# Last layer's weight parts: loaded in one run, or one piece behind every second weight step

### What is the reference?

```python
# layer 0: shared base weight plus low-rank updates weighted by cond
x = x + x @ W_base.T + b_base + 2.0 * sum_e cond[:, e] * ((x @ As[e].T) @ Bs[e].T)
# layer 1: top 2 of 8 experts by softmax of cond, plus a shared expert; 256 -> 1024 -> 256
x = x + sum_{e in top2} w_e * (gelu(x @ gate[e]) * (x @ up[e])) @ down[e] + shared(x)
# layer 2: the one expert of argmax cond, with biases; 256 -> 512 -> 256
x = x + (silu(x @ W_up.T + b_up) * (x @ W_gate.T + b_gate)) @ W_down.T + b_down
# layer 3: each batch's weight is mixed from 8 masked weights
w_bot = einsum('bg,got->bot', cond, weight * mask)
x = x + einsum('bnt,bot->bno', x, w_bot) + bias
```

### What was edited?

The loop over iterations 1 to 3 is unrolled in SyncE's program, and behind the weight loads of steps 1, 3, 5 and 7 of each of them one piece of `parts` is issued: row band 0 in iteration 1, band 1 in iteration 2, band 2 in iteration 3. The four pieces of band 3 are issued behind the last load of the phase and ahead of the first four loads of layer 2. The same 16 pieces are moved, and the wait in front of `build_columns` is the same. Nothing changes on the other engines.

```diff
--- before.py
+++ after.py
@@ -45,6 +45,7 @@
 LEVELS = 3
 N_TOP1 = (NB + NE * (BLK - 1)) // BLK
 SLOTS2 = N_TOP1 * BLK
+
 assert N_WIDE == N_PAIR + 1 and N_WIDE % 2 == 1 and N_FOUR % 2 == 0 and N_TOP1 % 2 == 0
 assert I1 == 4 * STEPH and H2 == 2 * STEPH
 assert RAWS == I1 // STEPH
@@ -72,6 +73,7 @@
 PIECE_STEPS = 5
 PARTS = 3
 PART_OF_KIND = (0, 1, 2, 2)
+assert N_FOUR // 2 == len(PART_OF_KIND) and RAWS == QUARTERS
 
 
 def wait(eng, sem, value):
@@ -1283,7 +1285,7 @@
     with nc.Block() as block:
         @block.sync
         def _(sp):
-            def load(it, first=0):
+            def load(it, first=0, behind=()):
 
                 for s in range(first, spi):
                     t = it * spi + s
@@ -1294,19 +1296,24 @@
                     wait(sp, s_wlo, t - RAWS + 1)
                     wait(sp, s_dlo, t - RAWS + 1)
                     load_step(sp, mem, wts, s_raw, e, s % spb, s % RAWS)
-
+                    if behind and s % 2 == 1:
+                        load_parts(*behind[s // 2])
+
+            def load_parts(kind, q):
+
+                rows = slice(q * ROWP, (q + 1) * ROWP)
+                dst = mem["parts"][kind * ROWP:(kind + 1) * ROWP,
+                                   q * (COL3 // QUARTERS):(q + 1) * (COL3 // QUARTERS)]
+                sp.dma_start(dst.rearrange("r (c x) -> r c x", x=STAGE),
+                             parts_of[:, PART_OF_KIND[kind], rows].rearrange("c r x -> r c x"))\
+                    .then_inc(s_parts, 16)
 
             if layer == 1:
                 load(0, first=RAWS)
-                for kind, part in enumerate(PART_OF_KIND):
-                    for q in range(QUARTERS):
-                        rows = slice(q * ROWP, (q + 1) * ROWP)
-                        dst = mem["parts"][kind * ROWP:(kind + 1) * ROWP,
-                                           q * (COL3 // QUARTERS):(q + 1) * (COL3 // QUARTERS)]
-                        sp.dma_start(dst.rearrange("r (c x) -> r c x", x=STAGE),
-                                     parts_of[:, part, rows].rearrange("c r x -> r c x")).then_inc(s_parts, 16)
-                with sp.Fori(1, n_it) as i:
-                    load(i)
+                for it in range(1, n_it):
+                    load(it, behind=[(it - 1, q) for q in range(QUARTERS)])
+                for q in range(QUARTERS):
+                    load_parts(len(PART_OF_KIND) - 1, q)
             else:
                 sp.dma_start(btab, d["btab"]).then_inc(s_btab, 16)
                 with sp.Fori(1, n_it) as i:
```

### Where does the old version spend its time?

The page is one execution under the profiler, slowest core; times in us unless marked ns, Lnnn a source line. Parts: engine busy times, 40 slices in busy tenths (PEclk is TensorE's granted clock), DMA queues, the critical chain, the costliest instruction groups (busy, mean ns, idle before and its releaser), DMA issues. The chain is left out here.

```text
span 1274.2 us, 27922 instructions
## 1 busy us (share of the span) xinstructions
PE 1203.7 (94%) x8180; PEld 1059.9 (83%) x8180; DVE 887.2 (70%) x1352; ACT 709.7 (56%) x1185; POOL 479.0 (38%) x780
## 2 busy tenths in 40 slices
PE   6969999999999999999999999678998999999898
PEld 5958888888888888888888888578998999999787
DVE  6746677767766677677667767346876898888575
ACT  2435555555555555555555555235665877777353
POOL 5532333334323432343234312221322567667222
PEclk8989999999999999999999999898999999999999
DMA  5122444444444444444444444295554355543122
GB/s 152 54 99 77 161 162 154 156 162 163 154 156 163 163 154 156 163 163 154 156 163 163 153 157 166 70 219 180 191 179 146 125 178 193 172 173 124 26 49 68
DMA packets 57122, 185.29 MB, mean 145 GB/s; under 512 B 6368, under 2 KB 29152, under 8 KB 57056
## 3 DMA queue, kind: packets, MB, share of 16 engines
q1 hardware_dynamic: 57056, 184.45, 43.4%
HBM read 177.09 MB, written 7.34 MB: 145 GB/s over the span
## 5 line engine op out<-in xcount | busy, mean ns | idle before, releaser
L663 PE MATMUL bank<-xg,whl 128*128 128x256 f32 (+1 forms) x896 | 288.6, 322 | 22.1 <-POOL xg L1352 10.5
L665 PE MATMUL bank<-xg,whl 128*128 128x256 f32 (+1 forms) x896 | 286.8, 320 | 0.0
L664 PE MATMUL bank<-xg,whl 128*128 128x256 f32 (+1 forms) x896 | 286.7, 320 | 0.0
L663 PE MATMUL bank<-ahl,whl 128*128 128x256 f32 (+1 forms) x608 | 208.8, 343 | 24.1 <-DVE ahl L1603 18.4
L665 PE MATMUL bank<-ahl,whl 128*128 128x256 f32 (+1 forms) x608 | 202.8, 334 | 0.0
L663 PEld LDWEIGHTS bank<-xg,whl 128*128 128x128 f32 x896 | 170.9, 191 | 38.0 <-POOL xg L1352 10.7
L664 PE MATMUL bank<-ahl,whl 128*128 128x256 f32 (+1 forms) x608 | 202.5, 333 | 0.0
L664 PEld LDWEIGHTS bank<-xg,whl 128*128 128x128 f32 x896 | 171.2, 191 | 13.3
L665 PEld LDWEIGHTS bank<-xg,whl 128*128 128x128 f32 x896 | 171.0, 191 | 13.2
L1045 ACT ACTIVATE ahl<-bank 128x512 fp32r<-128x512 f32 x136 | 81.7, 601 | 157.1 <-DVE bank L1127 157.1
L882 POOL TENSOR_TENSOR acc<-acc,y 128x128 f32 x168 | 104.5, 622 | 152.9 <-DVE y L1174 56.7
(11 more groups left out here) (191 smaller groups left out, 2664.1 us busy)
## 6 DMA issues: line engine op xcount, KB each, us to landing
raw<-in_w SPq DMA_DIRECT2D x208, 768.0 KB, 4.4
acc<-in_x SPq DMA_DIRECT2D x8, 512.0 KB, 3.6
parts<-w_parts SPq DMA_DIRECT2D x16, 256.0 KB, 5.8
out<-gel SPq DMA_DIRECT2D x24, 128.0 KB, 2.4
stage<-in_weight SPq DMA_DIRECT2D x16, 128.0 KB, 3.9
stage<-in_mask SPq DMA_DIRECT2D x16, 128.0 KB, 4.0
w_parts<-stage SPq DMA_DIRECT2D x32, 64.0 KB, 3.6
w_parts<-last SPq DMA_DIRECT2D x16, 64.0 KB, 3.7
```

Source lines behind the costliest of these rows:

```text
L663: mm(out, w_lo, x_hi, start=start, stop=False, **kw)
L664: mm(out, w_hi, x_lo, start=False, stop=False, **kw)
L665: return mm(out, w_hi, x_hi, start=False, stop=stop, **kw)
```

### What were the times without the change?

| | |
|---|---|
| time, median of 3 runs | 1275.96 us (1272.55 to 1276.07) |
| profiled execution: its own time, its span | 1275.96 us, 1274.2 us |
| granted TensorE clock, mean | 0.979 |
| PE busy | 1203.7 us (94%) |
| DVE busy | 887.2 us (70%) |
| ACT busy | 709.7 us (56%) |
| POOL busy | 479.0 us (38%) |
| DMA moved | 185.29 MB, 145 GB/s over the span |
| `parts` loads | 16 of 256 KB, 833.5 to 853.2 us |

### Did it help?

The kernel now needs 1.3% less time.

The median fell from 1274.35 us (1272.55 to 1276.07, 4 runs) to 1257.77 us (1256.22 to 1259.22, 4 runs): ratio 0.9874, 95% interval 0.9857 to 0.989. So the kernel became 16.6 us, or 1.3%, faster. A fourth run of the kernel before, 1272.73 us, had moved its median from 1275.96 to 1274.35 us. The profiled execution after the change has a span of 1256.6 us, and took 1258.39 us.

The account below looks back on a forecast made before the run. TensorE was taken to set the time in the layer-1 phase, with one hole from the moved transfers: 1275.96 - 18.0 + 0.5 = 1258.5 us, range 1255 to 1263; faster 0.95, same 0.03, slower 0.02.

Parts of the forecast that it names:

- small losses: Allowance added to the forecast time after removing the hole: 0.5 us.
- The size of the hole: TensorE, 850 to 875 us in layer 1: 60 matmuls worth 7.0 us, so the hole is worth 18.0 us.
- Nothing is given back: Layer-1 phase: interleaved pieces raise the DMA share from 0.56 to 0.65 to 0.75, below full, and delay no weight load.
- the lead of the loads: A weight load goes out about 10.6 us ahead of its split and lands in 4.4 us, hiding 1.3 us more.
- The last four pieces: Taking about 5 us, they go out some 20 us before the phase ends and arrive before TensorE wants them.
- The feared rival: Loads beside twelve interleaved pieces come 2 us late each, 24 us lost for 18 won: 1282 us; slower given 0.02.
- What a piece costs SyncE: Each piece of `parts` holds SyncE for 20.80 / 16 = about 1.3 us.
- Why the next weight load was late: SyncE issues sixteen pieces in one 20.80 us run, so the next weight load goes out only at 855.43 us.

### Why was the prediction right, and where its picture of the queue was off?

The prediction forecast 1258.5 us, from the removal of one hole in TensorE's work worth 18.0 us, and 0.5 us of small losses. Measured were 1257.77 us. That the two are only 0.7 us apart is in part luck: the forecast started from 1275.96 us, where the median of four runs is 1274.35 us, so the gain was 16.6 us and not 17.5, and single executions of the kernel before ranged from 1271.2 to 1278.0 us. The interval of the ratio puts the gain at 14.0 to 18.2 us, with the forecast inside. The main cause of the gain: the sixteen pieces of `parts`, 4.19 MB, no longer lie in one block ahead of the next weight load. With nothing but the pieces put back into one run, the loop still unrolled, the kernel took 1275.12 us, against 1275.49 us for the kernel before measured beside it.

**The size of the hole (right).** The forecast of 18.0 us was taken by counting matmuls over 25 us against the steady rate of 8.5 per us, so that idle time and the time at half clock behind it were in one number. With the change, the first matmul behind the phase starts 18.8 us earlier, of which 18.2 us arose after 825 us. In the kernel before, ScalarE's split of the weights waited 17.5 us for them and TensorE 15.4 us for the split data; from 855 to 865 us TensorE did nothing, at a granted clock of 0.50:

```profile
ACT whl L1472 <- DMA raw<-in_w: 17.5, 1, 17.5
PE bank L663 <- DVE ahl L1603: 16.4, 3, 15.4
855.00:865.00 10.00, 0.00 (x0) 0.00 (x0) 0.72 (x1) 1.80 (x3) 0.00 (x0) 0.50 0.95 281
```

The half clock was part of the hole, some 2.6 us as an estimate (18.0 less 15.4): the granted clock was 0.50 (1.2 GHz) from 855 us on, after TensorE had run out of work at about 851, and still 0.50 from 865 to 870 us and 0.81 in the 5 us after that. With the change it is 1.00 in every window from 825 to 956 us.

**Nothing is given back (right, but the lead of the loads was taken too long).** The forecast held that the interleaved pieces would raise the DMA share to 0.65 to 0.75 and delay no weight load. So it was: the share was 0.69 from 840 to 935 us, with TensorE busy for 95.00 of 95 us. The weight loads took 4.8 us to land at the median and 5.8 us at most, where 4.4 us had been the median before the change. The prediction put the lead between issue and use at 10.6 us; it is about 9.1 us (the load issued at 845.39 is split from 854.52 us on), still more than 5.8 us. The last four pieces, issued behind the last load of the phase, were out by 940 us and landed in 9.0 us at most, ahead of their use at 956.2 us. The feared rival, in which twelve weight loads come 2 us late each because of the piece beside them and the time is 1282 us, did not appear: no split waited for weights between 815 and 956 us. The 0.5 us for small losses is below what can be measured here.

**What a piece costs SyncE (mis-sized).** The prediction took 20.80 / 16 = 1.3 us of SyncE's time per piece; alone, a piece takes 0.43 us. The 1.3 us were a mean over a run whose issues took 0.43 to 4.4 us each. With the same bytes in stretches of 8 KB in place of 512 B, an issue of the run took 0.42 us at the median, so the long ones go with the many small stretches queued ahead, and not with the issue as such; what exactly SyncE waited for there was not measured.

**Why the next weight load was late (the step that failed, without harm to the sum).** The prediction told it as an issue that goes out late because SyncE is held by the run for 20.8 us. With the same bytes in one run, but read in 8 KB stretches (which leaves the wrong weights in layer 3, at the same work), SyncE was done with the run after 8.5 us and issued the weight load 11 us sooner, yet the load landed at the same 863 us, after 19.2 us on the way, and the kernel took 1276.25 us. What holds the load is the run's bytes in the queue ahead of it, even where it is issued early. The Trainium skill, "DMA: Bandwidth & Descriptors", section "Queues, rings and completion order", states that each DMA engine consumes the descriptors of one ring in order; the trace with large stretches agrees: the run's last piece landed at 861.7 us and the weight load behind it at 863.4 us.

**How the loss depends on the run.** Taken together, the longest wait behind a run is the run's own transfer time less a slack of 2 to 5 us, as the weight loads are issued ahead of their use:

| bytes ahead of one weight load | rate | transfer time | wait of the split, longest | kernel |
|---|---|---|---|---|
| 16 pieces, 32 partitions | 213 GB/s | 19.7 us | 17.5 us | 1275.5 us |
| 16 pieces, 128 partitions | 303 GB/s | 13.8 us | 9.0 us | 1267.2 us |
| 8 pieces, twice | 213 GB/s | 9.8 us | 6.0 us | 1269.1 us |
| 4 pieces, four times | 213 GB/s | 4.9 us | 2.3 us | 1258.2 us |
| 1 piece, behind two weight loads | | | none | 1257.8 us |

The transfer time is bytes by rate, an estimate: 262,144 bytes per piece, and the rate of a window in the midst of the run, from 845 to 855 us of the kernel before and from 840 to 850 us of the one with 128 partitions. Another explanation would be that the pieces cost the same in any arrangement, because they fill the DMA engines while they move. It fell with the pieces in runs of four, one ahead of the loads of each iteration: three quarters of the bytes still moved in bursts ahead of a weight load, and the kernel was at 1258.2 us, not at the 1270 us that this explanation gives. TensorE itself takes up about 2 us of a wait (17.5 us at the split, 15.4 us at TensorE), so a wait of 2.3 us hardly shows in the time.

**Why the run was so long.** The packet size was not it: 8 KB instead of 512 B left 208 GB/s. The destination was: pieces of the same bytes and packets that went to 128 instead of 32 partitions (again with the wrong weights in layer 3) moved at 303 GB/s, and the kernel took 1267.2 us. Their order of reading in DRAM differed as well, but reading each piece as one contiguous stretch had not raised the rate. The Trainium skill, "SBUF — State Buffer", section "Door 1: The DMA port swizzle", states that partitions 0 to 31 reach 8 of the 16 ports, with some 218 GB/s at most, and all 128 partitions reach 16; the 208 to 213 GB/s and 303 GB/s agree with it. That row bands 1 to 3 are each held to half of the ports was not measured apart.

**Open.** With the one run issued by GpSimd, the kernel took 1264.3 us, 11.2 us less than with the run on SyncE: four splits still waited 11.1 us in total. The Trainium skill, "DMA: Bandwidth & Descriptors", section "Issuing engines are not separate DMA queues", states that transfers of all issuing engines run on the same 16 DMA engines; the waits that remained agree. How much of the 6.5 us that were left against the interleaved pieces comes from sharing alone is not settled, as the run also began 14 us earlier and in other packets.

### What carries over to other kernels?

A bulk transfer that is needed late should not stand in one block ahead of a just-in-time load: spread it, or cut it into runs whose transfer time (bytes by the rate their partitions allow) stays within the slack of the next load, 2 to 5 us in the table above. A run of four pieces was as good here as single ones, so the granularity need not be fine. Price the hole by missing matmuls against the steady rate, which takes the half clock behind it along, and look at the landing of the late load as well as at its issue before you say what held it.

### What did the runs show of the hardware that was not expected?

- SyncE's time for one and the same 4.19 MB run was 20.8 us in 512 B stretches and 8.5 us in 8 KB stretches, while the data moved at 208 to 213 GB/s in both: a free issuing engine says nothing of the transfers behind it.
- Transfers to 32 partitions filled the DMA share (1.04) at 213 GB/s; to 128 partitions the same share (1.03) went with 303 GB/s. A DMA share of 1.0 does not mean that the core's bandwidth is reached.
- When the transfers to 32 partitions came from GpSimd's queue, with weight loads beside them, the sum was 293 GB/s from 835 to 845 us, above the 213 GB/s of the run from SyncE's queue.
